# A mixture-of-experts router whose threshold search is written out and shared differently among the engines

**Trace summary.** The page is one execution under the profiler, slowest core; times in us unless marked ns, Lnnn a source line. Parts: engine busy times, 40 slices in busy tenths (PEclk is TensorE's granted clock), DMA queues, the critical chain, the costliest instruction groups (busy, mean ns, idle before and its releaser), DMA issues. The chain is left out here.

```text
span 3061.1 us, 46953 instructions
## 1 busy us (share of the span) xinstructions
PE 2833.1 (93%) x17729; PEld 2175.1 (71%) x17729; DVE 1822.0 (60%) x2758; ACT 1300.4 (42%) x2200; POOL 1525.2 (50%) x994
## 2 busy tenths in 40 slices
PE   5999999999999999999999951599999999999998
PEld 4677777777777777777777630488888888788887
DVE  4776776777677677777767738535343443535331
ACT  3555565665565556556555520122222232322221
POOL 2787787787777778777877742111111211111111
PEclk8999999999999999999999975699999999999999
DMA  5455545545555454654545321113233332323321
GB/s 172 118 154 146 170 135 160 150 128 156 160 147 145 143 160 136 170 160 122 155 147 170 105 77 55 55 38 100 64 80 87 71 86 53 110 43 94 74 45 19
DMA packets 147301, 348.97 MB, mean 114 GB/s; under 512 B 16240, under 2 KB 17520, under 8 KB 140976
## 3 DMA queue, kind: packets, MB, share of 16 engines
q1 hardware_dynamic: 130736, 311.93, 34.5%
q0 software_dynamic: 14336, 33.56, 6.1%
q10 hardware_dynamic: 2048, 1.05, 0.1%
HBM read 227.33 MB, written 117.70 MB: 113 GB/s over the span
## 5 line engine op out<-in xcount | busy, mean ns | idle before, releaser
L659 ACT ACTIVATE probs<-ps_exp 128x512 f32<-128x512 f32 x1024 | 611.3, 599 | 468.6 <-PE ps_exp L490 457.8
L843 DVE TENSOR_REDUCE mx<-ps_max 128x1 f32<-128x512 f32 x1024 | 670.7, 685 | 181.6 <-PE ps_max L480 177.3
L990 POOL TENSOR_TENSOR psumk<-psumk,probs 128x1024 f32<-128x1024 f32 x256 | 612.2, 2391 | 27.8 <-ACT probs L659 1.7
L1674 POOL DMA_INDIRECT out<-y,idx_out x64 | 102.8, 1606 | 919.3 <-DVE y L1570 683.7
L990 POOL TENSOR_TENSOR psumk<-probs 128x1024 f32<-128x1024 f32 x128 | 304.4, 2378 | 365.4 <-PE ps_av L518 339.1
L490 PEld LDWEIGHTS ps_exp<-qs,ks 100*128 100x128 f32 x2048 | 367.9, 190 | 153.7 <-DMA qs<-rows 50.7
L490 PE MATMUL ps_exp<-qs,ks 100*128 100x256 f32 x2048 | 435.7, 295 | 32.5 <-DMA qs<-rows 30.4
L480 PE MATMUL ps_max<-ks,qs 98*128 98x512 f32 x1024 | 399.7, 411 | 15.5 <-DVE mx L843 11.2
L1428 PE MATMUL ps_h<-exT_hi,ew_hi 128*128 128x512 f32 x1024 | 401.8, 392 | 1.5 <-DVE exT_lo L1546 1.5
L1428 PE MATMUL ps_h<-exT_lo,ew_hi 128*128 128x512 f32 x1024 | 399.2, 390 | 0.0
L1428 PE MATMUL ps_h<-exT_hi,ew_lo 128*128 128x512 f32 x1024 | 398.8, 389 | 0.0
(11 more groups left out here) (203 smaller groups left out, 4971.5 us busy)
## 6 DMA issues: line engine op xcount, KB each, us to landing
qs<-q_parts SPq DMA_DIRECT2D x192, 256.0 KB, 4.4
ks<-k_parts SPq DMA_DIRECT2D x192, 256.0 KB, 6.6
w_stage<-in_weights SPq DMA_DIRECT2D x48, 1024.0 KB, 4.9
tok<-in_x SPq DMA_DIRECT2D x32, 1024.0 KB, 6.8
k_parts<-k_st SPq DMA_DIRECT2D x64, 512.0 KB, 2.9
q_parts<-q_st SPq DMA_DIRECT2D x64, 512.0 KB, 6.5
ctx_f<-in_ctx SPq DMA_DIRECT2D x64, 256.0 KB, 7.4
out<-tok SPq DMA_DIRECT2D x64, 256.0 KB, 4.5
```

Of the source, the lines that this page charges most:

```text
L659: nc.scalar.activation(probs[:, kt, h, :], ps_exp[:, h, :], ACT.Exp, scale=SCALE).then_inc(exp_done, 1)
L843: nc.vector.tensor_reduce(out=mx[:, qt, pair:pair + 1], in_=ps_max[:, qt, :], axis=AX_X, op=ALU.max).then_inc(max_done, 1)
L990: nc.gpsimd.tensor_tensor(out=psumk[:, :, :], in0=probs[:, 0] if step == 0 else psumk[:, :, :], in1=probs[:, step + 1], op=ALU.add).then_i ...
L1674: pool.indirect_dma_start(out=out, out_offset=bass.IndirectOffsetOnAxis(ap=idx_out[:, i:i + 1], axis=0), in_=y[:, i % HTT, :], in_offset=N ...
```

**Timings so far.**

| what | value |
| --- | --- |
| time, median of 3 (lowest to highest) | 3062.48 us (3061.69 to 3066.61) |
| the profiled execution's own time | 3062.96 us |
| its span in the trace | 3061.1 us |
| mean granted TensorE clock | 0.968 of full speed |
| TensorE busy over the span | 2833.1 us (93%) |
| VectorE busy | 1822.0 us (60%) |
| ScalarE busy | 1300.4 us (42%) |
| GpSimd busy | 1525.2 us (50%) |
| instruction fetch queue (q8) | 115 packets, 1.88 MB |

**Task.**

```python
x = x + xattn(layernorm(x), ctx, ctx, mask, ...)
xn = layernorm(x).reshape(n, c)                      # n = 8192, c = 512
scores = (xn @ Wg.T).T                               # 8 experts x 8192 tokens
top_vals, token_idx = jax.lax.top_k(scores, capacity)   # capacity = 1024
token_w = jax.nn.softmax(top_vals, axis=-1)
xg = xn[token_idx]
h = jax.nn.silu(jnp.einsum('eic,ehc->eih', xg, W1)) * jnp.einsum('eic,ehc->eih', xg, W3)
y = jnp.einsum('eih,ech->eic', h, W2) * token_w[..., None]
x = x + zeros.at[token_idx.reshape(-1)].add(y.reshape(-1, c))
```

**Change tried.** The search's loop over digits is written out for VectorE and TensorE, with a constant for each digit in place of the shifted digits and the rescaled unit. The three candidates come from one exclusive-or, between the last digit and a prepared value (`pre`) that is formed while TensorE adds up the digit before. GpSimd splits four chunks instead of six in this stage, each in four pieces of 128x512; a piece starts once the candidates of a certain digit are formed, the last two once the threshold stands. Chunks 4 and 5 of expert 0 are split within expert 0 by ScalarE and VectorE, as they were already for the later experts. The row maximum, its way across the partitions and the exponentials move into the start of the search. The rank of the selected comes from two scans, of those above the threshold and of those equal to it, in place of a scan that waited for another's result. ScalarE instead of VectorE reads two of the three transposed lists, and the conversion of the row of numbers moves ahead of the first count.

```diff
     DIGITS = 15
+    WITH_SEARCH = 4
-            digits = rsb("digits", [P, 3], I32)
-            digit_one = rsb("digit_one", [P, 1])
+            digits = rsb("digits", [P, DIGITS, 3], I32)
+            pre = rsb("pre", [P, 3], I32)
             cands = rsb("cands", [P, 3], I32)
+            rank_eq = rsb("rank_eq", [P, S])
...
-                for i in range(2):
-                    pe.wait_ge(count_done, i + 1)
-                    nc.tensor.matmul(ps_tot[:, 0:1], same, count[:, 0:1], start=True, stop=True).then_inc(total_done, 1)
-                with pe.Fori(1, DIGITS + 1) as i:
-                    pe.wait_ge(count_done, 3 * i + 2)
+                pe.wait_ge(count_done, 1)
+                nc.tensor.matmul(ps_tot[:, 0:1], same, count[:, 0:1], start=True, stop=True).then_inc(total_done, 1)
+                pe.wait_ge(top_done, 1)
+                nc.tensor.matmul(ps_a[:, P:2 * P], top[:, :], ident, is_transpose=True, start=True, stop=True).then_inc(topT_done, 1)
+                pe.wait_ge(count_done, 2)
+                nc.tensor.matmul(ps_tot[:, 0:1], same, count[:, 0:1], start=True, stop=True).then_inc(total_done, 1)
+                pe.wait_ge(top_row_done, 1)
+                nc.tensor.matmul(ps_a[:, 2:3], top_row[0:1, 1, :], ones[0:1, 0:1], start=True, stop=True).then_inc(top_bc_done, 1)
+                for i in range(DIGITS):
+                    pe.wait_ge(count_done, 3 * i + 5)
...
-                nc.tensor.matmul(ps_a[:, 0:1], before, stat[:, 2:3], start=True, stop=True)
-                nc.tensor.matmul(ps_a[:, P:2 * P], top[:, :], ident, is_transpose=True, start=True, stop=True).then_inc(answers, 1)
-                pe.wait_ge(asks, 3)
-                nc.tensor.matmul(ps_a[:, 0:1], top_row[0:1, 1, :], ones[0:1, 0:1], start=True, stop=True).then_inc(answers, 1)
-                pe.wait_ge(asks, 4)
-                nc.tensor.matmul(ps_a[:, 0:1], same, stat[:, 5:6], start=True, stop=True).then_inc(answers, 1)
+                nc.tensor.matmul(ps_a[:, 1:2], before, stat[:, 1:2], start=True, stop=True).then_inc(totals_done, 1)
+                pe.wait_ge(rows_done, 1)
+                nc.tensor.matmul(ps_a[:, 3:4], before, stat[:, 2:3], start=True, stop=True).then_inc(rows_before, 1)
                 for k, src in enumerate((lo, hi, w)):
+                    if src is w:
+                        pe.wait_ge(sum_done, 1)
+                        nc.tensor.matmul(ps_a[:, 4:5], same, stat[:, 5:6], start=True, stop=True).then_inc(sums_done, 1)
                     pe.wait_ge(lists_ready, k + 1)
...
-                for k in range(CHUNKS):
+                for k in range(WITH_SEARCH):
                     act.wait_ge(w_in[k % 2], 16 * (k // 2 + 1))
                     nc.scalar.activation(w_hi[k][:, :, :], w_stage[:, k % 2, :].rearrange("p (c n) -> p c n", c=4), ACT.Copy).then_inc(w_hi_done, 1)
-                act.wait_ge(max_ready, 1)
-                nc.scalar.activation(ex[:, :], sc[:, :], ACT.Exp, bias=stat[:, 4:5]).then_inc(ex_done, 1)
+                    if k == 0:
+                        act.wait_ge(max_ready, 1)
+                        nc.scalar.activation(ex[:, :], sc[:, :], ACT.Exp, bias=stat[:, 4:5]).then_inc(ex_done, 1)
+                for k, dst in enumerate((loT, hiT)):
+                    act.wait_ge(listsT, k + 1)
+                    nc.scalar.activation(by_token(dst[:, :, :, :]), ps_t[k][:, :, :].rearrange("p c (b e) -> p c b e", e=E), ACT.Copy).then_inc(lists_read, 1)
...
-                for k in range(CHUNKS):
+
+                for n in range(4 * WITH_SEARCH):
+                    k, c = n // 4, n % 4
                     pool.wait_ge(w_hi_done, k + 1)
-                    nc.gpsimd.tensor_tensor(out=w_lo[k][:, :, :], in0=w_stage[:, k % 2, :].rearrange("p (c n) -> p c n", c=4),
-                                            in1=w_hi[k][:, :, :].bitcast(F32), op=ALU.subtract).then_inc(w_lo_done, 1)
+                    pool.wait_ge(cand_done, min(n + 2, DIGITS))
+                    if n + 2 > DIGITS:
+                        pool.wait_ge(limit_done, 1)
+                    piece = nc.gpsimd.tensor_tensor(out=w_lo[k][:, c, :], in0=w_stage[:, k % 2, c * 512:(c + 1) * 512],
+                                                    in1=w_hi[k][:, c, :].bitcast(F32), op=ALU.subtract)
+                    if c == 3:
+                        piece.then_inc(w_lo_done, 1)
...
+                for i in range(DIGITS):
+                    for value in (1, 2, 3):
+                        nc.vector.memset(digits[:, i, value - 1:value], value << low(i))
+                link(nc.vector.memset(cands[:, 0:1], 1 << 30))
                 dve.wait_ge(r_in, 32)
+                nc.vector.tensor_copy(numbers_b[:, :], numbers)
...
                 count_from(0.0, 0, work)
+                nc.vector.tensor_reduce(out=top[:, 0:1], in_=sc[:, :], axis=AX_X, op=ALU.max).then_inc(top_done, 1)
                 dve.wait_ge(total_done, 1)
...
+
                 count_from(cands[:, 0:1].bitcast(F32), 0, work)
+                nc.vector.tensor_tensor(out=pre[:, :], in0=thr[:, :].broadcast_to([P, 3]), in1=digits[:, 0, :], op=ALU.bitwise_xor)
+                dve.wait_ge(topT_done, 1)
+                link(nc.vector.tensor_reduce(out=top_row[0:1, 0, 0:E], in_=ps_a[0:1, P:2 * P].rearrange("o (b e) -> o e b", e=E), axis=AX_X, op=ALU.max))
+                nc.vector.tensor_copy(top_row[0:1, 1, :].rearrange("o (b e) -> o b e", e=E),
+                                      top_row[0:1, 0:1, 0:E].broadcast_to([1, B, E])).then_inc(top_row_done, 1)
                 dve.wait_ge(total_done, 2)
                 link(nc.vector.tensor_scalar(out=step[:, :], in0=ps_tot[:, 0:1], scalar1=float(CAP), scalar2=float(1 << 30), op0=ALU.is_ge,
                                              op1=ALU.mult))
-                nc.vector.tensor_tensor(out=thr[:, :], in0=thr[:, :], in1=step[:, :], op=ALU.bitwise_xor).then_inc(thr_done, 1)
-                with dve.Fori(1, DIGITS + 1) as i:
-                    dve.wait_ge(thr_done, i + 1)
-                    nc.vector.tensor_tensor(out=cands[:, :], in0=thr[:, :].broadcast_to([P, 3]), in1=digits[:, :], op=ALU.bitwise_xor).then_inc(cand_done, 1)
-                    dve.wait_ge(cand_done, i)
+
+                for i in range(DIGITS):
+                    nc.vector.tensor_tensor(out=cands[:, :], in0=pre[:, :], in1=step[:, :].broadcast_to([P, 3]), op=ALU.bitwise_xor).then_inc(cand_done, 1)
...
                     for j, seen in enumerate((work, sel, eq)):
                         count_from(cands[:, j:j + 1].bitcast(F32), j, seen)
-
-                    nc.vector.tensor_scalar(out=digits[:, :], in0=digits[:, :], scalar1=2, scalar2=None, op0=ALU.logical_shift_right).then_inc(bit_done, 1)
-
-                    dve.wait_ge(total_done, i + 2)
-                    nc.vector.tensor_scalar(out=step[:, :], in0=digit[:, :], scalar1=digit_one[:, :], scalar2=None, op0=ALU.mult).then_inc(step_done, 1)
-                    dve.wait_ge(step_done, i)
-                    nc.vector.tensor_scalar(out=digit_one[:, :], in0=digit_one[:, :], scalar1=0.25, scalar2=None, op0=ALU.mult).then_inc(bit_done, 1)
-                    dve.wait_ge(bit_done, 2 * i)
-                    nc.vector.tensor_tensor(out=thr[:, :], in0=thr[:, :], in1=step[:, :], op=ALU.bitwise_xor).then_inc(thr_done, 1)
-                dve.wait_ge(thr_done, DIGITS + 2)
+                    link(nc.vector.tensor_tensor(out=thr[:, :], in0=thr[:, :], in1=step[:, :], op=ALU.bitwise_xor))
+                    if i == 0:
+                        dve.wait_ge(top_bc_done, 1)
+                        nc.vector.tensor_scalar(out=stat[:, 4:5], in0=ps_a[:, 2:3], scalar1=-1.0, scalar2=None, op0=ALU.mult).then_inc(max_ready, 1)
+                    if i + 1 < DIGITS:
+                        link(nc.vector.tensor_tensor(out=pre[:, :], in0=thr[:, :].broadcast_to([P, 3]), in1=digits[:, i + 1, :], op=ALU.bitwise_xor))
+                    dve.wait_ge(total_done, i + 3)
+                    link(nc.vector.tensor_scalar(out=reached[:, :], in0=ps_tot[:, 0:3], scalar1=float(CAP), scalar2=0.0, op0=ALU.is_ge,
+                                                 op1=ALU.add, accum_out=digit[:, :]))
+                    link(nc.vector.tensor_scalar(out=step[:, :], in0=digit[:, :], scalar1=float(1 << low(i)), scalar2=None, op0=ALU.mult))
+                nc.vector.tensor_tensor(out=thr[:, :], in0=thr[:, :], in1=step[:, :], op=ALU.bitwise_xor).then_inc(limit_done, 1)
+                dve.wait_ge(limit_done, 1)
...
                 nc.vector.tensor_scalar(out=sel[:, :], in0=sc[:, :], scalar1=limit, scalar2=0.0, op0=ALU.is_gt, op1=ALU.add,
-                                        accum_out=stat[:, 0:1])
-                link(nc.vector.tensor_scalar(out=eq[:, :], in0=sc[:, :], scalar1=limit, scalar2=0.0, op0=ALU.is_equal, op1=ALU.add,
-                                             accum_out=stat[:, 1:2]))
```

(132 more changed lines are left out.)

**Predicted.** VectorE was taken to bound the serial stretch between attention and first expert, digit after digit, with a short TensorE total between. Terms -23 - 8 - 5 + 0.4 = -36 us gave 3027 us, range 3021 to 3037.

**After the run.** New time over old: 0.9900, so faster.

The changed kernel takes 3033.10 us (median of 4, 3030.39 to 3036.09) against 3062.09 us before (median of 4): ratio 0.9900, 95% interval 0.9884 to 0.9916, so 29.0 us faster. The profiled execution took 3036.09 us, with a span of 3034.1 us and a granted clock of 0.971.

What follows compares the result with a forecast made beforehand.

Steps and rivals of the forecast that it cites:

- the collision: In the digit search, VectorE's exclusive-ors wait under GpSimd's subtractions: 24 us excess, about 23 us expected to go.
- The worry that the counts would stall as well: Digit counts stall under GpSimd's pieces, 16 x 1.1 us; alone this would leave 3044 us; slower 0.03.
- The shorter digit: In each search digit, new candidates directly follow the scaled digit, without rescaling the unit: 0.55 us, 8 us over 15 digits.
- The other way to a slower time: Written-out search makes engines wait for instructions, some 3 us each digit; with stalled counts 3090 us; slower 0.03.
- The 0.4 us for the converted number row: In front of the search, the converted number row adds an estimated 0.4 us.
- Behind the threshold 5 us: Between search and first list work: maximum's round trip, exponentials' wait and two casts leave VectorE's path; estimated 5 us off.
- The experts were put at no change: In expert 0, two chunk splits are added, such as later experts already carry; nothing added to the time.
- time saved here comes off the end one for one: Between attention and first expert, one serial stretch: no expert work starts before the token lists, so savings shorten the whole time equally.

**Why the prediction was right.**

The main cause of the gain is that VectorE's exclusive-ors no longer wait under GpSimd's weight subtractions. The stretch that changed is the router, from VectorE's first fill behind the attention to the first work on the token lists; it lasted 113.0 us before and 78.0 us after. Put into the kernel before by itself, the new GpSimd part (four chunks in pieces of 128x512, all but the last two beside a digit's counts) took 22.2 us off the router and 20.2 us off the time. With the six whole subtractions put back into the changed kernel alone, the router was 20.9 us longer and the kernel took 3050.29 instead of 3031.76 us.

- The prediction took the collision as the largest loss, 24 us, and expected 23 us of it to go. That was right in kind and size: the loop's exclusive-ors went from 28.8 us to 4.7 us for the two kinds that existed before, and GpSimd's new part alone shortened the router up to the threshold by 23.2 us (89.7 to 66.5 us).
- Its reading, that the operation and not the digit's work was in the way, holds. With the six whole 4.5 us subtractions in place, but one operand of each exclusive-or kept in PSUM, the router lasted 76.8 us instead of 98.9 us. So what counts here is two operands in SBUF while GpSimd works, not the size of the VectorE instruction. The Trainium skill says the same in "SBUF — State Buffer", section "Who interferes with whom": a VectorE instruction with two SBUF inputs contends with a GpSimd instruction that reads SBUF, and one with at most one SBUF input, outside the two-port modes, does not. The trace agrees: 4.42 us with two SBUF operands, 0.16 us with one.
- The worry that the counts would stall as well, for 16 x 1.1 us, did not come true: a count has one SBUF input tensor and takes 0.75 us with a piece beside it, as without.
- The shorter digit was put at 0.55 us, 8 us in all; a digit fell from 3.96 to 3.44 us, 0.52 us. The other way to a slower time, waits of some 3 us for instructions in the written-out code, did not appear: the digits repeat at 3.44 us, and the one gap among them that breaks the pattern is 0.27 us. The 0.4 us for the converted number row did not show either: from the first fill to the first digit's candidates 7.0 us pass in both kernels.
- Up to the threshold the sum was -23 - 8 + 0.4 = -30.6 us; the trace has -30.8 us, of which GpSimd's part alone gives 23.2 us and the rest of the change 7.5 us.
- Behind the threshold 5 us were forecast and 4.2 us measured. What the prediction left out is that the last two pieces, released by the threshold itself, meet the first scan, which reads two SBUF tensors: it takes 2.25 us instead of 1.22 us. Where no piece runs there, with the whole subtractions put back, the tail is 18.0 us, 5.2 us less than before.
- The experts were put at no change. In the profile they are 0.5 us longer (1128.0 us), which shows no cost: over all eight traces this stretch lasts 1127.1 to 1129.1 us, and both ends belong to kernels in which expert 0 does not split the two chunks.
- The weak step was that time saved here comes off the end one for one. The router gave 34.9 us, the time 29.0 us at first and 31.2 us over all runs. In the traces the difference lies ahead of the router, in the attention, whose code is the same: it ended 4.5 to 7.5 us later in the three traces of the change than in the one of before. There TensorE was granted 1.2 instead of 2.4 GHz for 51.2 to 61.4 us, against 47.8 us before; at half the clock that is an estimated 1.7 to 6.8 us. The prediction had no term for this. Whether the changed program has a part in it was not settled.

**What to carry to other kernels.**

When a tiny VectorE instruction sometimes lasts as long as a GpSimd instruction, look at where its operands are: here an exclusive-or with two SBUF inputs waited for the GpSimd subtraction to end, and took up to 4.47 us where it takes 0.16 us alone; the cost was GpSimd's length (4.50 us), not its own. Two remedies worked here: cutting the GpSimd work into pieces that fit under VectorE instructions with one SBUF input and starting them there (router 98.9 to 78.0 us, with two of six chunks moved away as well), or keeping one operand of the short instructions in PSUM, which needs no schedule (98.9 to 76.8 us). With the first, ask what the last pieces meet: two of them cost a scan 1.0 us. A saving on a serial stretch should be read from that stretch as well as from the whole time, which here varies by some 9 us between runs of one kernel (3059.14 to 3068.71 us for the kernel before), and the granted clock ahead of the stretch should be looked at before a later start is laid to the change.

**What the runs showed of the hardware that was not expected.**

- Between two GpSimd subtractions back to back, VectorE got one exclusive-or through and the next then waited 4.42 us through the whole second one. The pair of subtractions took 8.96 us, against 8.99 us where the exclusive-ors had one operand in PSUM, so all the waiting fell on VectorE.
- A scan of two SBUF tensors is held up as well: 2.25 us beside GpSimd, 1.22 us alone.
- The attention, the same code in all eight traces, ended anywhere from 1820.7 to 1828.1 us, and the time for which TensorE was granted 1.2 GHz in it lay between 47.8 and 61.4 us.
- The subtraction of 128x512 takes 1.27 us, a little over a quarter of the 4.50 us of 128x2048: an estimated 0.19 us more for each piece (1.268 x 4 = 5.07 us, less 4.50 us, over three more instructions). Back to back, without their gates, eight pieces took 9.85 us, 1.23 us each.
